# A fused attention and mixture-of-experts kernel: first group's routing reordered, filler products, and K's mask on ScalarE

### What is the reference?

```
x = x + n(x) * cumulative_decay(ctx * ctx)          # r = 0.9 r + ctx_t^2 along the 64 tokens; n is a layernorm
xn = rmsnorm(n(x));  sn = rmsnorm(slot_embeds)      # 8 experts x 64 slots, D = 128
logits = einsum('bnd,esd->bnes', xn, sn)
dispatch = softmax(logits, over n);  combine = softmax(logits, over all e*s)
slots = einsum('bnd,bnes->besd', xn, dispatch)
h = gelu(slots @ w1 + b1);  eo = h @ w2 + b2        # hidden 512
x = x + einsum('bmd,bnm->bnd', eo, combine)
Q, K, V = linear(n(x)), linear(ctx), linear(ctx)    # 16 heads of 8
qk = Q K^T;  t = exp(clip(MLP(mean, max, variance of its softmax)))   # one t per head
x = x + linear(softmax(qk / (2 t)) @ V)
x = x + 0.5 * (silu(n(x) @ fc1 + b) @ fc2 + b)      # fc1, fc2 are dequantised int32
```

### What was edited?

- The order of the pieces and all tables STEPS_AT are new. In iteration -1 TensorE now issues the prefix product and the transposes of ctx ahead of the constants.
- In route the transposed logits and the dispatch softmax (over tokens) come ahead of the row logits and the combine softmax, for all engines; the scaling of DT goes in two halves. For group 0 its transposes use the banks pair and mix, and its slots of j = 0 the bank at.
- The squares and sums of the slots, and the scaling of snT, are on ScalarE in place of VectorE. The loads of ctx go ahead of those of x, those of group 1 stand after the second pair of weights.
- keep_clock issues products with ident that nobody reads: 3, 1 and 1 in iteration -1, and 2, 6, 6 and 6 in the last group.
- KM is made by ScalarE, four copies in each of two steps, between KT and y2T.

```diff
-    "act": {"attend": (1, 2, 6, 13, 15, 19, 21, 21, 23, 24, 24, 27, 32), "feed": (7, 7), "turn": (1,),
-            "route": (1, 12, 13, 21, 21, 23, 23, 26, 28, 28), ...
+    "act": {"attend": (0, 3, 5, 5, 9, 14, 14, 19, 21, 22, 23, 23, 24, 28, 32), "feed": (6, 6), "turn": (1,),
+            "route": (1, 11, 11, 22, 22, 23, 24, 26, 28, 28), ...
-ORDER = [("first", 0) ... ("first", 4), ("second", 0, 0) ... ("second", 0, 3), ("first", 5), ("first", 6), ...
+ORDER = [("first", 0) ... ("first", 5), ("second", 0, 0) ... ("second", 0, 3), ("first", 6), ("first", 7), ...
...
+            def keep_clock(n, bank):
+                for _ in range(n):
+                    pe.matmul(bank[:, 0:TOK], ident[:, :], ident[:, :].unsqueeze(1).to_broadcast([128, T, 128]), start=True, stop=True)
...
             def first_consts():                       # ScalarE
-                act.wait_ge(s["dve_consts"], 3)
+                act.wait_ge(s["slots_in"], 16)
+                for c in range(4):
+                    ins = act.activation(slot_sq[:, c, :], slot_rows[:, c, :], ACT.Square, accum_out=slot_n[:, c:c + 1])
+                ins.then_inc(s["slot_sums"], 1)
+                yield
+                act.wait_ge(s["slotT_up"], 1)
+                act.wait_ge(s["g12_ready"], 1)
+                act.activation(snT[:, :], at[1], ACT.Copy, scale=g12[:, :]).then_inc(s["snT_ready"], 1)
                 yield
...
             def attend(g):                            # ScalarE, after KT
+                act.wait_ge(s["KT_ready"], nth(g, 1, 1))
+                if before(g):
+                    act.wait_ge(s["S_up"], nth(g, T, 0))
+                for half in range(2):
+                    for h in range(4 * half, 4 * half + 4):
+                        ins = act.activation(KM[:, :, h, :], KT[:, :].rearrange("p (b n) -> p b n", b=GB), ACT.Copy, scale=head8[:, h:h + 1])
+                    if half == 1:
+                        ins.then_inc(s["KM_ready"], 1)
+                    yield
...
                 for q in range(2):                    # VectorE, route
+                    c = slice(2 * q, 2 * q + 2)
                     dve.wait_ge(s["expD_ready"], nth(g, 2, q + 1))
-                    ins = dve.tensor_reduce(sumD[:, 2 * q:2 * q + 2, :], DT4[:, 2 * q:2 * q + 2], AX, ALU.add)
-                link(ins)
-                link(dve.reciprocal(sumD[:, :, :], sumD[:, :, :]))
-                dve.tensor_tensor(DT4, DT4, sumD[:, :, :].unsqueeze(3).to_broadcast([128, EP, GB, S]), ALU.mult).then_inc(s["DT_ready"], 1)
-                yield
+                    link(dve.tensor_reduce(sumD[:, c, :], DT4[:, c], AX, ALU.add))
+                    link(dve.reciprocal(sumD[:, c, :], sumD[:, c, :]))
+                    dve.tensor_tensor(DT4[:, c], DT4[:, c], sumD[:, c, :].unsqueeze(3).to_broadcast([128, 2, GB, S]), ALU.mult).then_inc(s["DT_ready"], 1)
+                    yield
...
-                for h in range(HP):                   # VectorE, attend
-                    ins = dve.tensor_scalar(KM[:, :, h, :], KT[:, :].rearrange("p (b n) -> p b n", b=GB), head8[:, h:h + 1], None, ALU.mult)
-                ins.then_inc(s["KM_ready"], 1)
```

More of the change, by code:

```diff
@@ L65 @@
 FIRSTS = 2 * E
-ORDER = [("first", 0), ("first", 1), ("first", 2), ("first", 3), ("first", 4), ("second", 0, 0), ("second", 0, 1), ("second", 0, 2),
-         ("second", 0, 3), ("first", 5), ("first", 6), ("first", 7), ("first", 8), ("second", 1, 0), ("second", 1, 1), ("second", 1, 2),
+ORDER = [("first", 0), ("first", 1), ("first", 2), ("first", 3), ("first", 4), ("first", 5), ("second", 0, 0), ("second", 0, 1),
+         ("second", 0, 2), ("second", 0, 3), ("first", 6), ("first", 7), ("first", 8), ("second", 1, 0), ("second", 1, 1), ("second", 1, 2),
          ("second", 1, 3), ("first", 9), ("first", 10), ("first", 11), ("first", 12), ("second", 2, 0), ("second", 2, 1), ("second", 2, 2),
@@ L74 @@
 STEPS_AT = {
[L75 to L83, removed]
@@ L90 @@
-    "sp": {"feed": (32,), "route": (19,), "first_route": (3,), "last_feed": (4,)},
+    "pe": {"attend": (0, 1, 4, 11, 12, 13, 21, 22, 23, 25, 27, 27, 29, 31, 32), "feed": (4, 10, 12), "turn": (2,),
+           "route": (4, 12, 12, 19, 23, 27, 28, 28), "later_consts": (4, 32), "first_route": (1, 2, 10, 28, 28, 28, 28, 29),
+           "first_consts": (5, 5), "last_attend": (0, 0, 3, 3, 3, 3, 12, 13, 13, 14, 22, 22, 22, 22, 27),
+           "last_feed": (0, 2, 8)},
+    "dve": {"attend": (0, 0, 0, 3, 8, 8, 11, 12, 12, 20, 20, 21, 27, 27, 31, 32), "feed": (1, 4, 8), "turn": (0,),
+            "route": (1, 3, 7, 7, 7, 18, 19, 20, 20, 21, 21, 23, 28, 28), "later_consts": (12, 17), "split_later": (8, 17),
+            "first_route": (6, 14, 14, 15, 16, 17, 18, 18, 22, 22, 22, 22, 23, 23), "first_consts": (15, 16),
+            "split_first": (22, 27), "last_attend": (4, 19, 20, 20, 21, 25, 25, 25, 25, 25, 25, 25, 27, 28, 29, 29),
+            "last_feed": (7, 17, 27)},
@@ new lines @@
+    "act": {"attend": (0, 3, 5, 5, 9, 14, 14, 19, 21, 22, 23, 23, 24, 28, 32), "feed": (6, 6), "turn": (1,),
+            "route": (1, 11, 11, 22, 22, 23, 24, 26, 28, 28), "later_consts": (27, 29), "split_later": (9, 9),
+            "first_route": (0, 1, 5, 5, 8, 16, 16, 17, 32, 32), "first_consts": (0, 3), "split_first": (15, 27),
+            "last_attend": (0, 3, 3, 3, 4, 8, 10, 10, 11, 11, 27, 28, 29, 29, 29), "last_feed": (5, 5)},
+    "pool": {"attend": (1, 10, 29), "feed": (1,), "turn": (8, 16), "route": (2, 25), "later_consts": (11, 26),
+             "first_route": (19, 31), "first_consts": (21,), "last_attend": (2, 19, 31), "last_feed": (24,)},
@@ L91 @@
+    "sp": {"feed": (21,), "route": (3,), "first_route": (32,), "last_feed": (28,)},
 }
@@ L283, in build @@
         ra = [ra2[:, 0:512], ra2[:, 512:1024]]
-        slot_banks = [ra, [hid[0][:, :], hid[1][:, :]]]
         def last(g):
@@ L294, in build, with slot_banks, weight_banks @@
         at = [at2[:, 0:512], at2[:, 512:1024]]
+        def slot_banks(g, j):
+            return [hid[0][:, :], hid[1][:, :]] if j == 1 else ra if before(g) else at
+        def weight_banks(g):
+            return ra if before(g) else [pair[:, :], mix[:, :]]
         def tile_banks(g, j):
@@ L304, in feed_banks @@
         def feed_banks(g):
-            return (hid[0][:, :], hid[1][:, :], pair[:, 0:TOK]) if ended(g) else (at[0], at[1], mix[:, TOK:2 * TOK])
-        names = """vecs_in slots_in mats_in w1_hi_ready w1_lo_ready weights0_in weights1_in weights2_in weights3_in cast_in pool_consts dve_consts pool_pre dve_pre pre_pow pre_pow_out
+            return (hid[0][:, :], hid[1][:, :], hid[1][:, 0:TOK]) if ended(g) else (at[0], at[1], mix[:, TOK:2 * TOK])
+        names = """vecs_in slots_in mats_in w1_hi_ready w1_lo_ready weights0_in weights1_in weights2_in weights3_in cast_in pool_consts dve_consts pool_pre dve_pre slot_sums slot_norms slots_scaled g12_ready snT_ready
             vecs_up w_up w_down slotT_up later_consts
@@ L321, in build @@
         VECS, MATS, CASTS = 11, 7, 7
-        ROUTE_STEPS, ATTEND_STEPS = 10, 17
+        ROUTE_STEPS, ATTEND_STEPS = 12, 17
         @block.sync
@@ L334, in load @@
                 if before(g):
-                    sp.wait_ge(s["x1_ready"], nth(g, 1, 0))
-                sp.dma_start(x_in[:, :, :], group(x_groups, g)).then_inc(s["x_in_ready"], 16)
-                if before(g):
                     sp.wait_ge(s["kv_ready"], nth(g, 1, 0))
@@ L340, in load @@
                 sp.dma_start(ctx_in[:, :, :], group(ctx_groups, g)).then_inc(s["ctx_in_ready"], 16)
+                if before(g):
+                    sp.wait_ge(s["x1_ready"], nth(g, 1, 0))
+                sp.dma_start(x_in[:, :, :], group(x_groups, g)).then_inc(s["x_in_ready"], 16)
             def twice(row):
@@ L370, in _ @@
                 sp.dma_start(w2[:, e, :, :], w2_in[:, e, :, :]).then_inc(s[f"weights{p}_in"], 16)
+                if p == 1:
+                    load(1)
             for k, src in enumerate((a["L1_xattn_Wq"], a["L1_xattn_Wk"], a["L1_xattn_Wv"], a["L1_xattn_Wo"])):
@@ L392, in route @@
             def route(g):
-                if not isinstance(g, int) or g + 1 < GROUPS:
+                if before(g) and (not isinstance(g, int) or g + 1 < GROUPS):
                     load(g + 1)
@@ L433, in first_consts @@
             def first_consts():
-                pool.wait_ge(s["pre_pow"], 1)
-                pool.tensor_tensor(slot_n[:, :], slot_n[:, :], half_power[:, :], ALU.pow).then_inc(s["pre_pow_out"], 1)
+                pool.wait_ge(s["slot_sums"], 1)
+                pool.tensor_tensor(slot_n[:, :], slot_n[:, :], half_power[:, :], ALU.pow).then_inc(s["slot_norms"], 1)
                 yield
@@ L520, in product @@
                 return pe.matmul(out, lhsT[1], rhs[0], start=False, stop=True)
+            def keep_clock(n, bank):
+                for _ in range(n):
+                    pe.matmul(bank[:, 0:TOK], ident[:, :], ident[:, :].unsqueeze(1).to_broadcast([128, T, 128]), start=True, stop=True)
```

(72 more changed lines are left out.)

### What did one profiled run look like?

The page is one execution under the profiler, slowest core; times in us unless marked ns, Lnnn a source line. Parts: engine busy times, 40 slices in busy tenths (PEclk is TensorE's granted clock), DMA queues, the critical chain, the costliest instruction groups (busy, mean ns, idle before and its releaser), DMA issues.

```text
span 475.4 us, 12033 instructions
## 1 busy us (share of the span) xinstructions
PE 424.6 (89%) x4778; PEld 354.9 (75%) x4778; DVE 354.9 (75%) x866; ACT 307.0 (65%) x580; POOL 56.6 (12%) x100
## 2 busy tenths in 40 slices
PE   2549989999999999999999999999999999997285
PEld 1229869787988888887988798888988797884174
DVE  5565747897798679877888779877888775747952
ACT  1345485589377938877577947884777847862461
POOL 3002001100220004000310013000500040001002
PEclk9978999999999999999999999999999999998578
DMA  4940000000000000000000000000000000000000
GB/s 117 328 137 12 12 2 1 23 2 1 1 23 14 3 1 11 11 11 0 0 22 11 0 0 11 11 11 0 2 2 13 1 1 1 14 1 1 1 1 22
DMA packets 15361, 10.00 MB, mean 21 GB/s; under 512 B 1078, under 2 KB 13920, under 8 KB 15328
## 3 DMA queue, kind: packets, MB, share of 16 engines
q1 hardware_dynamic: 15328, 9.53, 6.8%
HBM read 8.48 MB, written 1.05 MB: 20 GB/s over the span
## 4 chain that ended last, share of the span: by engine, by line
PE 71%; DVE 14%; ACT 8%; issue 4%; SPq 1%; POOL 1%; DMA 0%; ACTq 0%; DVEq 0%; POOLq 0%
PE pair L583 19%; PE hid L518 6%; PE hid L519 5%; PE hid L520 5%; PE at L685 3%; PE ra L605 3%; PE at L613 3%; PE mix L555 3%; PE mix L723 2%; PE at L768 2%; PE ra L632 2%; PE ra L621 2%; PE at L717 2%; PE mix L780 2%; ACT hT L817 2%
## 5 line engine op out<-in xcount | busy, mean ns | idle before, releaser
L817 ACT ACTIVATE hT<-hid,vecs 128x256 f32<-128x256 f32 x256 | 102.8, 473 | 84.0 <-PE hid L520 82.9
L583 PE MATMUL pair<-w,hT 128*64 128x128 f32 x2048 | 123.3, 275 | 1.3 <-ACT hT L817 1.1
L583 PEld LDWEIGHTS pair<-w,hT 128*64 128x64 f32 x2048 | 111.0, 137 | 16.5 <-issue 11.7
L518 PE MATMUL hid<-slotsT_hi,w_hi 128*128 128x256 f32 x256 | 82.7, 323 | 2.8 <-DVE slotsT_lo L1097 2.3
L519 PE MATMUL hid<-slotsT_lo,w_hi 128*128 128x256 f32 x256 | 72.2, 282 | 0.0
L520 PE MATMUL hid<-slotsT_hi,w_lo 128*128 128x256 f32 x256 | 72.1, 282 | 0.0
L518 PEld LDWEIGHTS hid<-slotsT_hi,w_hi 128*128 128x128 f32 x256 | 48.6, 190 | 14.5 <-issue 12.2
L519 PEld LDWEIGHTS hid<-slotsT_lo,w_hi 128*128 128x128 f32 x256 | 48.8, 191 | 0.3
L520 PEld LDWEIGHTS hid<-slotsT_hi,w_lo 128*128 128x128 f32 x256 | 48.6, 190 | 0.0
L488 POOL TENSOR_TENSOR f_pow<-f_pow_in,power 128x4 f32<-128x4 f32 x8 | 8.1, 1018 | 288.4 <-DVE f_pow_in L1212 288.4
L1032 DVE TENSOR_TENSOR eo<-pair,b_all 128x512 f32<-128x512 f32 x32 | 21.9, 684 | 14.8 <-PE pair L583 14.8
(11 more groups left out here) (212 smaller groups left out, 801.4 us busy)
## 6 DMA issues: line engine op xcount, KB each, us to landing
exps<-in_L_ffn_w SPq DMA_DIRECT2D x4, 512.0 KB, 7.4
w<-in_L_ffn_w SPq DMA_DIRECT2D x4, 512.0 KB, 7.6
x_in<-in_x SPq DMA_DIRECT2D x8, 128.0 KB, 2.2
ctx_in<-in_ctx SPq DMA_DIRECT2D x8, 128.0 KB, 2.0
out<-res SPq DMA_DIRECT2D x8, 128.0 KB, 1.8
KM<-in_L_ffn_fc_q SPq DMA_DIRECT2D x2, 256.0 KB, 4.6
KM<-in_L_ffn_fc_scales SPq DMA_DIRECT2D x2, 256.0 KB, 5.0
Dm<-in_L_ffn_slot_embeds SPq DMA_DIRECT2D x1, 256.0 KB, 3.0
```

Source lines behind the costliest of these rows:

```text
L518: pe.matmul(out, lhsT[0], rhs[0], start=True, stop=False)
L583: ins = pe.matmul(pair[64 * k:64 * k + 64, 128 * b:128 * b + 128], hT[:, p, k, c, 64 * b:64 * b + 64], w2[:, 2 * p + k, c, :], start=(c == ...
L817: ins = act.activation(hT[:, e // 2, e % 2, c, :], hid[half][:, TOK * (c % 2):TOK * (c % 2) + TOK], ACT.Gelu, bias=vecs[:, C_B1 + HC * e + ...
```

### How fast was the old version?

| | before |
|---|---|
| time, median of 3 (range) | 479.9 us (479.24 to 480.11) |
| profiled execution, its own time | 477.42 us |
| its span | 475.4 us |
| TensorE matmul busy | 424.6 us (89%) |
| TensorE weight load busy | 354.9 us (75%) |
| VectorE busy | 354.9 us (75%) |
| ScalarE busy | 307.0 us (65%) |
| GpSimd busy | 56.6 us (12%) |
| granted clock of TensorE, mean | 0.964 |

### What was predicted before the run?

TensorE was taken to pace the steady groups (48.95 of 50 us busy), with chains of waits at both ends; 479.9 - 7.5 (opening) - 1.5 (ending) - 1 (steady groups) = 469.9, predicted as 470.0 us, range 465.0 to 474.0.

### Faster or slower?

Change in run time: -3.1%.

The changed kernel takes 465.15 us (median of 4, 462.95 to 466.27) against 479.99 us (median of 4, 479.24 to 480.11) for the kernel before on the same chip: ratio 0.9688, 95% interval 0.9651 to 0.9725. The profiled executions took 465.15 and 477.42 us, with spans of 463.1 and 475.4 us, so the two traces account for 12.3 us of the 14.8 us between the medians; the other 2.6 us are that the traced execution of before was shorter than its timed ones.

The account below looks back on a forecast made before the run.

Parts of the forecast that it names:

- the eight groups' expert parts: Steady groups: -0.1 us a group expected, about -1 us in all.
- The opening: Before the first expert product: earlier prefix product, squares on ScalarE, dispatch softmax first, scaling in halves; -7.5 us in all.
- a better clock behind Dw: Opening: clock was 0.71 between 24 and 36 us; a shorter gap and filler products should return about 1 us.
- a steady one: A group where TensorE sets the pace, 48.95 of 50 us busy; the change was expected to give -0.1 us.
- about 1 us a group can be won: Steady groups: the most that could be gained, as TensorE is busy 48.95 of 50 us at full clock.
- VectorE lose 3.3 us a group with the mask: Steady groups: VectorE's work falls by 3.3 us a group, while ScalarE's grows by about 3.
- the danger that the forecast named: Eight groups: copies and reordered steps delay gelus, TensorE loses 1.5 us each, about 483 us; chance of slower 0.07.
- The end: Last group's closing chain: mask copies, fillers and the moved feed step together give -1.5 us.
- its own terms, +1.2, -1.5 and -1: Ending: scores later behind the copies, full clock for Q and scores, other group's feed step off the last chain.
- The forecast's reason for a loss: Ending: eight copies near 0.35 us each precede y2T's copy on ScalarE, so scores start about 1.2 us later.
- 1.5 us at Q and the scores: Ending: fillers give full clock for Q and the scores, about -1.5 us.
- this feed step leaving the last chain: Ending: the other group's feed step no longer stands in the last chain, about -1 us.

### Why was the prediction right in its direction and too small in its size?

The forecast was 470.0 us, with a range of 465.0 to 474.0; the kernel before took 479.99 us and the changed kernel 465.15. The time lies at the low edge of the range, and the gain of 14.8 us (12.3 between the traced executions) is larger than the 9.9 forecast. That it still lies inside the range is in part luck, as two errors had opposite signs: between the traces the eight groups' expert parts gave 6.8 us where 1 was forecast, and the end lost 1.3 us where a gain of 1.5 was forecast. The main cause of the measured outcome is the way up to the end of the first group: its x2 (x with the experts' result added) comes at 67.27 us in place of 77.14, 9.9 of the 12.3 us. The largest part of that is a wait: TensorE now issues the first group's prefix product (the running sums of ctx squared) before it waits for the vector loads. With that order alone put back, x2 of the first group came at 73.82 us and the kernel took 473.74 us. The second cause is the new order of the expert pieces and steps: the five middle groups take 50.90 us each in place of 51.92, and 52.10 with the old order and tables put back and the mask on VectorE (469.79 us in all).

**The opening was forecast at -7.5 us and measured -6.8.** This step held: prefix product 5 us earlier, xn 4.3 us earlier, Dw (the dispatch weights as the slots' products read them) 7.0 us earlier, first expert product at 28.46 us in place of 35.22. Of its parts the order of the two softmaxes is small: with the combine softmax put first again for the first group, Dw was ready 0.9 us later and the first expert product started 0.7 us later. The forecast gave about 1 us to a better clock behind Dw, from a shorter gap and filler products. From Dw to the first expert product it took 6.8 us, and 6.5 before, so this term did not come. Without any fillers x2 of the first group came at 66.67 us, against 65.95 to 67.89 in kernels that have them and the early prefix product: nothing to be seen.

**The first group's expert part was counted as a steady one, at -0.1 us.** It was 3.1 us shorter. Before, it had a stretch of 3 us at a clock of 0.50 (1.2 of 2.4 GHz), after a chain of short products and gaps, and a wait of 1.5 us for the scaled dispatch weights of the next group. The wait was gone with the old order and tables put back too, so it went with the new route (dispatch softmax first, scaling in halves). The page "TensorE: Matmul & The Clock Gate" of the Trainium skill, section "What's actually happening", states the same two levels, 1.2 and 2.4 GHz; this trace agrees, with 0.50 and 1.00. The part that comes from the clock is not firm: three of the variants (the mask back, the combine softmax first, no fillers) had a clock of 0.50 to 0.63 in their first expert products again, and their x2 still came within 0.7 us of the changed kernel's; those products had started 1.4 to 2.2 us earlier.

**The middle groups are the step that failed in size.** The forecast read -0.1 us a group out of "about 1 us a group can be won"; measured were -1.02 a group, -5.1 in all. TensorE was not busy for 1.03 us of a group before and for 0.35 after. The named wait, 0.7 us in front of the transposes of the probabilities, went away; with the old order and tables it was back at 1.0 us. Which entries did it was not tried. A table in which every position has been chosen anew must be read against the list of TensorE's waits, one by one; I read it only for whether the mask would delay the gelus. The forecast also had VectorE lose 3.3 us a group with the mask; in the kernel before the eight copies took 2.80 us of a middle group.

**The mask's engine brings nothing, as forecast, but only in the new table.** With the mask back on VectorE the middle groups took 50.90 us, the same, and the kernel 466.47 us, within the spread. With the mask's move alone on the kernel before, the kernel took 500.25 us in its traced execution (median of five 508.2) against 477.42: the copies stand ahead of y2T, and TensorE, which works in order, waited 2.5 us a middle group for it in front of the Q product. This is the danger that the forecast named (a delay for TensorE in every group), on another product than the gelus. The page "PSUM — Partial Sum Buffer" of the Trainium skill, section "Engine vs sequencer instructions", states that ScalarE's queue is strictly first in, first out and that matmuls start in program order; the 2.5 us agree with it. ScalarE also pays more for the mask than VectorE did: 3.30 us for the eight copies of the last group against 2.19.

**The end was forecast at -1.5 us (its own terms, +1.2, -1.5 and -1, add up to -1.3) and measured +1.3, with +1.6 more in group 7.** The forecast's reason for a loss, that the mask stands ahead of y2T, was not what held it up: the mask ended at 422.77 us (419.47 and 3.30), and the copy of y2T at 423.15 still sat 0.38 us idle for the transposes of y2. In the traces y2 itself is late, 4.0 us after x2 in place of 2.4, because VectorE now does the other group's feed steps (h, y and h3T) ahead of it, and V behind them, and the scores start 7.5 us after x2 in place of 5.7. With the mask on VectorE again y2 is just as late (4.0 us), and the scores start 7.5 us after x2 there too: they wait for Q, which was ready at 426.97 us, 0.08 us behind the mask; the end took 45.55 us against 45.53. That the feed steps are the cause is read from the order of the rows and was not tried alone. The forecast gave -1 us to this feed step leaving the last chain: it left the place ahead of the probabilities' transposes and came to stand ahead of y2. From the scores on, the end is 0.5 us shorter. The scores do run at full clock now (1.09 us in place of 1.99), but with or without fillers. The fillers were credited with 1.5 us at Q and the scores; they act elsewhere. Without them the scores still took 1.09 us, but the transposes of the probabilities took 1.94 us in place of 1.04 and the last feed's first products 3.78 in place of 1.99, and the end was 2.7 us longer (468.52 us in all). Before, with no fillers, the transposes took 1.05 us right behind the other group's fc1 products (3.71 us); so the fillers here make good what moving that feed step takes away. The 1.6 us of group 7 come with the new order and tables (46.07 us with the old ones): TensorE waits 1.9 us for a gelu and 1.6 us for the probabilities there, and this group has no next group's routing beside it.

What stays open: how the 1.02 us of a middle group divide between the order of the pieces and the single table entries; how the opening's gain divides beside the early prefix product (with it put back the first expert product still started at 33.53 us, 1.7 earlier than before; the earlier loads of ctx and ScalarE's share of the slots were not tried alone); and how much of group 0's gain would be left at one and the same clock.

### What carries over to other kernels?

In a kernel whose engines issue in fixed order, the first thing that an engine waits for in the opening delays all that stands behind it: look for work whose inputs land early behind a wait for inputs that land late, and move it ahead. One entry of a table was worth more here (6.5 us at the first group's x2) than all rearrangement of the middle (5.1 us). Moving work to an engine that has room gains nothing unless the list of waits names the engine that it leaves, and it can stop a third engine through what it delays in the new queue; move the consumer back in the same step. Before real work is moved away from a place ahead of products that the end waits for, look at what that leaves TensorE idle. Here fillers paid only there, after a long idle stretch (2.7 us), and not in the opening; and they can be too many: in the last group the transposes stood about 1 us behind them.

### What did the runs show that I had not expected?

- Products of the opening can take twice their time while the granted clock reads 1.00. The row logits of the kernel before, timeline, in a window whose clock is given as 1.00:

```profile
15.49 3.63 PE L605 MATMUL ra<-snT,xnT 128*128 128x512 f32 x4 [0.54 <-ACT xnT L831]
```

  The same four records take 1.9 us in a middle group. With fillers the row logits of the changed kernel took 1.88 us at 14.49 us; without them 2.89 us at 14.08. With the fillers these products were faster, and yet x2 did not come earlier: without them the slot products later in the opening took 1.13 us in place of 2.08 for the first half, and the first expert product started at 26.29 us, as early as in the kernels with them (26.32 to 28.46).
- Kernels with the same opening differed by 2 us between their traced executions in where the experts start, and by less than 1 us in x2 of the first group. The changed kernel's trace started them at 28.46 us and had its x2 at 67.27; with the mask back they started at 26.42 and x2 came at 67.89, with a clock of 0.50 from 26.42 to 30 us. A start that is read alone says little about the time.
